# At most four transfers by index in a row on GpSimd, with all five engine sequences found anew

**Profiler page.** One profiled execution on the slowest core, in us unless ns is written; L12 is line 12 of the kernel. 1 busy time (PEld: TensorE's weight loads), 2 busy tenths in 40 slices (PEclk: granted clock), 3 DMA queues, 4 the chain that ended last, 5 costly groups with the idle time before them and its releaser, 6 DMA issues.

```text
span 1524.6 us, 41782 instructions
## 1 busy us (share of the span) xinstructions
PE 1324.5 (87%) x15198; PEld 1006.8 (66%) x15198; DVE 1150.1 (75%) x3641; ACT 809.9 (53%) x1312; POOL 674.3 (44%) x727
## 2 busy tenths in 40 slices
PE   5676897778977888888998799999999999999998
PEld 1243675566756666666776677777786676777776
DVE  3588789678757688879988577667698777786774
ACT  1154565535544455444555466677676646546662
POOL 0137647775556437757777432040322444320100
PEclk8588998999979999999999889899999987989999
DMA  9001322332143114222332221121110110000000
GB/s 283 1 15 56 95 85 87 102 84 71 59 121 103 55 52 117 73 58 62 109 94 82 73 85 43 30 69 40 45 37 10 30 36 20 20 19 5 14 11 22
DMA packets 128040, 94.24 MB, mean 62 GB/s; under 512 B 15723, under 2 KB 119302, under 8 KB 127590
## 3 DMA queue, kind: packets, MB, share of 16 engines
q1 hardware_dynamic: 109536, 56.72, 12.8%
q0 software_dynamic: 16384, 33.59, 7.6%
q10 hardware_dynamic: 1926, 1.27, 0.3%
HBM read 45.90 MB, written 45.61 MB: 60 GB/s over the span
## 4 chain that ended last, share of the span: by engine, by line
PE 56%; DVE 23%; ACT 10%; issue 6%; POOL 4%; DMA 1%; POOLq 0%; DVEq 0%; SPq 0%
PE bank L737 11%; PE bank L800 4%; PE bank L753 3%; PE bank L961 2%; PE bank L600 2%; PE bank L774 2%; PE sums L978 2%; POOL rows L1822 2%; DVE heads_store L1138 2%; PE bank L556 2%; PE bank L828 2%; POOL y_in L1839 2%; PE bank L587 1%; DVE heads_store L1218 1%; PE sums L992 1%
## 5 line engine op out<-in xcount | busy, mean ns | idle before, releaser
L1839 POOL DMA_INDIRECT y_in<-ys,r_result x256 | 275.3, 1075 | 84.1 <-issue 72.3
L1822 POOL DMA_INDIRECT rows<-store,r_slot x256 | 262.4, 1025 | 96.5 <-issue 73.0
L737 PE MATMUL bank<-u_xp_odd,w_hi 128*128 128x128 f16 x1216 | 140.1, 231 | 12.0 <-ACT u_xp_odd L1601 8.7
L737 PE MATMUL bank<-u_xp_even,w_hi 128*128 128x128 f16 x1216 | 135.6, 225 | 15.3 <-ACT u_xp_even L1601 9.6
L737 PE MATMUL bank<-u_xp_odd,w_lo 128*128 128x128 f16 x608 | 128.1, 228 | 0.0
L737 PE MATMUL bank<-u_xp_even,w_lo 128*128 128x128 f16 x608 | 123.6, 222 | 0.0
L737 PEld LDWEIGHTS bank<-u_xp_even,w_hi 128*128 x1216 | 83.5, 100 | 41.4 <-issue 22.7
L737 PEld LDWEIGHTS bank<-u_xp_odd,w_hi 128*128 x1216 | 88.1, 103 | 33.6 <-issue 16.1
L1791 POOL TENSOR_SCALAR ve_last<-mv_last 128x4 f32<-128x4 f32 x16 | 3.5, 220 | 207.7 <-DVE mv_last L1131 207.6
L1791 POOL TENSOR_SCALAR ve_head<-mv_head 128x4 f32<-128x4 f32 x48 | 12.4, 258 | 172.1 <-DVE mv_head L1131 170.2
L800 PE MATMUL bank<-w_packed,heads_store 128*128 128x128 f32 x512 | 82.6, 308 | 2.1 <-DVE heads_store L1448 1.5
(11 more groups left out here) (356 smaller groups left out, 3751.6 us busy)
## 6 DMA issues: line engine op xcount, KB each, us to landing
u_rows<-rows SPq DMA_DIRECT2D x304, 64.0 KB
ys<-u_y_even SPq DMA_DIRECT2D x38, 256.0 KB
ys<-u_y_odd SPq DMA_DIRECT2D x38, 256.0 KB
rows<-store,r_slot POOLq DMA_INDIRECT x256, 2.3
y_in<-ys,r_result POOLq DMA_INDIRECT x256
out_dram<-x SPq DMA_DIRECT2D x16, 256.0 KB, 2.3
x<-x_dram SPq DMA_DIRECT2D x13, 256.0 KB, 8.9
rows<-blank SPq DMA_DIRECT2D x48, 64.0 KB, 1.7
```

What stands on the lines that cost most here:

```text
L737: ins = pe.matmul(B[:, of_block[j]], of_expert(wp, e, 2 * part + which), s.xp[:, xp, of_block[j]], start=(n == 0 and j == 0), stop=(n == 2 ...
L1822: pool.indirect_dma_start(row_dram[g], bass.IndirectOffsetOnAxis(route.slot[g][:, i, t:t + 1].bitcast(U32), 0), rows[:, groups[g].first * ...
L1839: pool.indirect_dma_start(fetch.y[i][:, t, k, :], None, y_dram[g], bass.IndirectOffsetOnAxis(route.result[g][:, k, t0 + t:t0 + t + 1].bitc ...
```

**Old kernel.**

| what | before |
|---|---|
| time, median of 3 runs | 1514.48 us (1500.57 to 1528.5) |
| the profiled execution: its time, its span | 1526.35 us, 1524.6 us |
| granted TensorE clock, mean | 0.916 |
| busy PE, PEld, DVE | 1324.5, 1006.8, 1150.1 us |
| busy ACT, POOL | 809.9, 674.3 us |
| transfers by index: scatters, fetches | 256, 256 |
| between 100 and 900 us: busy PE, busy POOL, mean granted clock | 666 us, 501 us, 0.93 |
| chain of waits: share of the scatter's transfers | 2% |
| warming matmuls | 305 |

**Task.**

```python
    x = L0_attn_x
    x = x + 0.5 * _L0_ffn_ref(_layernorm(x, axis=-1), ...)
    x = x + _L0_attn_ref(_layernorm(x, axis=-1), ...)
    x = x + 0.5 * _L0_ffn_ref(_layernorm(x, axis=-1), ...)
    x = x + 0.5 * _L1_ffn_ref(_layernorm(x, axis=-1), ...)
    x = x + _L1_attn_ref(_layernorm(x, axis=-1), ...)
    x = x + 0.5 * _L1_ffn_ref(_layernorm(x, axis=-1), ...)
    return x
...
        idx = jax.lax.top_k(biased, TOP_K)[1]
        weights = jnp.take_along_axis(scores, idx, axis=-1) * ROUTE_SCALE
        cw = jnp.sum(jax.nn.one_hot(idx, E, dtype=x.dtype) * weights[..., None], axis=1)
        h1 = jnp.einsum('td,efd->etf', xt, w1) + b1[:, None, :]
        h3 = jnp.einsum('td,efd->etf', xt, w3) + b3[:, None, :]
        a = swiglu(h1 * h3)
        y = jnp.einsum('etf,edf->etd', a, w2) + b2[:, None, :]
        routed = jnp.einsum('te,etd->td', cw, y)
```

**Modification.** GpSimd's program now counts the transfers by index that it has issued since the last point at which it waited for a normalization's mean and variance. Before a fifth in such a run it waits until the fourth has landed, and then counts from zero again.

The strings of all five engines are new. GpSimd has the same 1,232 letters in another order, and VectorE, ScalarE and SyncE also have theirs in another order. TensorE's string grows from 1,746 to 2,429 letters, and all 683 that are added are "z": 988 in place of 305.

```diff
+RUN = 4
...
+class Run:
+
+
+    def __init__(self):
+        self.length, self.last, self.sent = 0, None, {}
+
+    def broken(self):
+        self.length = 0
+
+    def issued(self, semaphore):
+        self.sent[id(semaphore)] = self.sent.get(id(semaphore), 0) + 1
+        self.length, self.last = self.length + 1, (semaphore, 16 * self.sent[id(semaphore)])
+
+    def full(self):
+        return self.length == RUN
...
             "tensor": (
-                "pppppzzzzzzzppppppppzpppppcccaazzzzzzzzzzzzzzzzzzzzzzzzzzzzzzabbbaabbcaaarrrrbbbcbbzzzzzzzzzzzzzzzzz"
...
+                "ppzpppzzzzzzzpppppppppaazzzzzzaaappppcczzcbbbaazazbbcrrrzzzrbbzzbzzzzzzcbbzzzzzzzzzzzzzzzbcccaaazzbba"
...
             "pool": (
-                "bcaaaaaaaaasbbbbbbbbsccccccccssbbbbbbbbssssssaaaaaaaassccccccccssssssbbbbbbbbsaaaaaaaasccccccccsssss"
...
+                "cabaaaaaaaasbbbbbbbbssccccccccsssbbbbbbbbssssaaaaaaaassccccccccsssssbbbbbbbbssaaaaaaaaccccccccssssss"
...
         def pool_program(pool):
             on = Waiting(pool)
+            run = Run()
+
+            def room():
+                if run.full():
+                    on.wait_ge(*run.last)
+                    run.broken()
 
             def root(s, which, c, a, b):
                 on.wait_ge(*s.by_vector.at("mv", which, c))
+                run.broken()
...
                 for i in range(2):
+                    room()
                     pool.indirect_dma_start(
                         row_dram[g], bass.IndirectOffsetOnAxis(route.slot[g][:, i, t:t + 1].bitcast(U32), 0),
                         rows[:, groups[g].first * T + t, :, :].rearrange("p k d -> p (k d)"), None, bounds_check=spare - 1,
                         oob_is_err=False).then_inc(scattered[g], 16)
+                    run.issued(scattered[g])
...
+                room()
                 pool.indirect_dma_start(
                     fetch.y[i][:, t, k, :], None, y_dram[g],
                     bass.IndirectOffsetOnAxis(route.result[g][:, k, t0 + t:t0 + t + 1].bitcast(U32), 0),
                     bounds_check=groups[g].units * N - 1, oob_is_err=False).then_inc(fetched[i], 16)
+                run.issued(fetched[i])
```

More of the change, by code:

```diff
@@ L400, in build @@
             "tensor": (
-                "pppppzzzzzzzppppppppzpppppcccaazzzzzzzzzzzzzzzzzzzzzzzzzzzzzzabbbaabbcaaarrrrbbbcbbzzzzzzzzzzzzzzzzz"
-                "zzzzzzzzzzzbcccaaazbbabbbacccccaaarrrrrcccbbbbrrzrbaaazzzzzzzzzzzzzzzzzzabbbrrrrracccccaaauzwrrrrruz"
-                "ucccwbbbwuuuuwwwaaauwwcccbbuuuwzwzzzzwuucwuzzuwbbbcuauauwwcccwwrrrrrwaaauuuwzzzzzzzzzzzzzzzzzzwbbbuw"
-                "rrruaaabaawbrrrrruubbbaaacccwrrrrrccuwwuwuwzzzzwcccaaaauuauwwwrrrrrzuwurrraaawuuuuuwwaaaawawuuuawbbb"
@@ L405, in build @@
[L405 to L418, removed]
+                "ppzpppzzzzzzzpppppppppaazzzzzzaaappppcczzcbbbaazazbbcrrrzzzrbbzzbzzzzzzcbbzzzzzzzzzzzzzzzbcccaaazbba"
@@ new lines, in build @@
+                "bbbzaccczzzzzczzzcaaarrrrrbbbcccbrrrbaaazzzzzzzzzzzzzzzzabbbrrrrzzzrcccacaazzzzzazzczurrrrrwuzzucccz"
+                "zwwbbbuzzuuuwwwuaaawwcccbbuuuwwzuzzzzwzzzucwwcbbzzbauuuzzuzzzzzzzzzaucczzzzzzzcwzwwwwrrrrraazzzzauuu"
+                "wzzzzzzzzzzzwzzuzzzuwbbzbrrzzzzzzzzzzzraazaazzzzbzawrrrrzzzzzzzzzzzzrbuuaaabbzbwcczzzzzzcrrrrzzzzzzz"
+                "rczzuuuwwwzzzzzzzzcuzzzzuaaazzzawuwcczzcazzzzzzzzzzzzuuwzzzzzzwwzzwuuwaaazzzzzzuurrrrzrwzzzzzwwzuaaa"
+                "arrzrzawuuuwabbbzzbzzzauzzabzzzzzzauccczcbwwbcbazzauuwzzcbuzzcuuaazzabzbaazzcwzzzzzzzzzcaaabbzbuzuwz"
@@ new lines, in build @@
+                "zbcczzbwwzzuaaaaarrrrzrwzzwbbbawcccazzzzucawwzzwczzauzzzzzzzzzwcczcaauzzzzzzuwzuuwzzwaaazzzzzuawauzz"
+                "zzzzzzzzzzzuwrrrrraaawrrrwwwwuuuwuuzuuuwwwzwwuzzzuzzzzzuuwwzzzzuwuzzzuwwwwbbbbuzzuzzzzzzzzzzzzzzzubw"
+                "bzzzbwuzzzzzzzzzuzbzzuccczzcbaaazazzzzzwbzbcuwwuzzzzcbbbczzbwbzczzacwwuubbbwzzwuczzcazuzzwazzzzuwzzw"
+                "uuccczaucabbbzzzzbczzuzzuwzzzzzzzzzzwcccaawrrrrrbaaauzzzzuwzbabwzzzzaccczzczbcbaaauwzzzzwzzwbbuwzzzz"
+                "uzzzzczzzzzzzcwuzzzubbbczubzuaaaazzzzzczzzzzzzbwwccrrrrzzzzzzrzubbzzbzzzaawcczzzcauuwzczzzwzzaazzzcu"
@@ new lines, in build @@
+                "bbbzzzzbzuzzbaaubwwzzbcccwaaauuazbawbwuccczzzzcbbcaaaurrrrrwwczzcbbbuzzzwcwcbbwuurrzzrbbbaaaaucczazz"
+                "uwzzzzzzzzzzzwaawucczzczzwuuzzzzzazzccbbbbzzzzazzzzzwbcccaarrrrrzzzzzzzzzzzzzzzzzzzzzzzzzzzzzzbuwwuw"
+                "baazzzzazzzzzbzzzaazzzzzbuccczzzzzzcwaazzzazzzcbbuuzzuwcubbzzzzbczzzzzzzzzzzzuzzbbzzzzcaaaawwuuzzzzz"
+                "zczazzwczczzwbbzzzzbarrrrruwazzuccczzzzawzzwzzzzzwacuzzzzcuzzzzzuzwwucccuaazuwwwzzzwuuwuzuaazzzzauaz"
+                "zzauuwzzzzzzzzzzzzzzzzzzzwwrrrrraazzzzzzzzzzawzuuzzzzzzzzzuwuuuzzzzzurrzrwzzwzzwwzzzzwummmzzzzzzzzzz"
@@ new lines, in build @@
+                "zzzzzzmzzzzmzmuzuwwwnnnnmwwmnzmzzzztnnutwwzzzzwmmmmnzzzzzzzzuttzmzztnuttwwztzztztuutwwuzzzvmtttvvwvv"
+                "zmtzztumvuwmztuzzzututwnnnnzzznvwwlllwtlnzzuummmzmnttzzzzzzzzzvvtnvvtztlvlzzntlwuutlmtuwmooouwzwuzzv"
+                "zouuwmuvoovvvwowzuuzzzzvozztuzzzulllnnnnuwwlzwttztnltzztzzwltzzzzwztzzzzvwwlvlvvvuuzvmnmwuzuwooozwto"
+                "ozzzzzuwwnzzotzzzzommmzmzzzzuwzzuzotzzzzzztzztnmuunwwttttztzmvwwzmtmvvmnnnznvvtttvnntzzttzzzzttntlll"
+                "lzzlmmmzzzzzzzzzzmnttlmtnvvvlvttvttvvltnnnnmnmoooznvtoomvvvttzvnotttmllzzzzzlontlzttvlolnlvlvmmmmtmv"
@@ L419, in build @@
+                "vzmzvnnnntztmtmnntttzzzzzttooomtooottzzzvzzzznzztmmmmzzottvnvvzzvtotvztzzvntzmlllmvttvvltvlttvtlmnnn"
+                "znztzltnmlmoootozzzzzzzzzzzzzonotzzzzzzzzzzzztmmmzzzzmzzznotnttvnvvvtovtvtvmnnnntnllzzzlnnttlltntztz"
+                "mlnltmvvvvtvtltmooomttvotttovvvttovtovtolllvtztzllzzzzzzztttvvvlttvltvtlooovozotzzttvvvottvttovvvvvv"
+                "ovlllzzzzlloozzzzzolooloolopr"
             ),
             "vector": (
-                "pppppppppppppapbcpapbapccpbapabarabbrraabrccbbrabcbcacbcbabcbrbbcabraccarcbcrcaarbcrrararbcrcbbarrar"
@@ L422, in build @@
[L422 to L431, removed]
@@ L432, in build @@
-                "tmtttvvvvnnltmtltmtllttnnntmmnvttvnnlllvvvvtonlvotnnvttootttvvvvmmmllmttooonnntllmmvtonlllnmvntlnttm"
-                "mtvvvvtmmmottnnottmtmtootmttmvooottnnnvottvvvvlvlntntmmttvtnllttnvvvvotlllmmmonntlmmtmootmtttooonnnt"
+                "pppppppppabppcppaapbcppcbapaapapbarbbrrabrccbbrabcbcaccbbabcbrbcbabraccarcbcrrcaarrabrcabrcrcbbrarar"
+                "brbaaccrarbcrruubcaccuwwuacwwuuuacuwwwwuwbbbuuuubuccwwwwbwcaracbruuuuracwwwuwararbacwaruuuabrrurcara"
+                "brbuwwwabrbcarraarrwrbcawuuuucuacraawwwcwawuuucuuwwwarwraaarrwrrauuuurbbuwwwaaabccawawuuucarbbaubbuc"
@@ new lines, in build @@
+                "cababcacbauuuuabubacaabbaacwwwacbrwbawcrbbcrcaarbcwwwawrcawuuucaacuacuwwwaawcwauuuauaaurarrrrarawwww"
+                "rwwwwuuuuwwuuuuuuwwwwbwbuuuuuwwwbwcwcraauuubbubcbubawwwbbbwbwccbbuuucucbbubccbaawwwwwcbbccabuuuucuww"
+                "wcawbcaracwrcacuuuraarucarabbuccbwwwabcawabawbccbaababbcuuuuuwwwbccawwbrbcuuurcrbbccurrcaauacbabbwww"
+                "accawbwaccbbaauuubacauubaccrabcbwwwabrwbbarccrawuuucbbacrucraucwwwbbbrbcabwrbaawccacuuucuubawwwbaccr"
+                "acacrwraacrbbawcbabuuubcabcuaabaawwwubbrccabwbcauuuwcubaucbrcbrcaarbccbrwwwcacwauuuawmmcauuccwwwcraw"
@@ new lines, in build @@
+                "cnuuuwauanuawwwawuuuuwaaurrrrararawwwuuuuwwuuuurrwwwmwuunwmmwwwmmmwnnwmtmtmtmttnnnuuutmmnnwwwttuuwtt"
+                "ntwtnttvtvuuummmvvvvttluumwwwmtmwwtlnnvttmlltuuututvnnnttvvvvunolllnwwwotlmmwwtnuuuunuvoovooowwwwuuu"
+                "vvvvultuowltttlltnnttwwwwwtvlllvluuuuvvvvmmmoumotmwwwwmwootmooottuuutuuotnnnmmttnwwwwtwntnvtntmmmtvm"
+                "tmtvvvvttlnnmttltmlltttnnntmmnvttvnlllntvvvvnovolnnttvtootttvvvvmmmllmttooonnntllmmvtonlllnmvntltntm"
+                "mtvvvvtmmmottnnottmtmtmootttmvooottnnnvotvvvvltvlntntmmttvnlltttnvvvvotlllommmnntlmmtmootmtttooonnnt"
@@ L437, in build @@
             "scalar": (
[L438 to L451, removed]
+                "ppppppppppppppaaabbccaaabcbbrcbcaaaabbbbcbabbbaccccarrrrracccbbbbcbaaaabarrrrrrrrbccccbaaaccrrrrrcub"
@@ new lines, in build @@
+                "bbbuwcuwwuwbaaaauuuwccccwauwwucbwbuuuwwbuucwwcwcuuarrrrrauuawuwwwwuuaaaabbbbuuwabwrrrrrrrrauaccccwbb"
+                "aburrrrrwcwucuuuccwaaaawuawawauwuuuwwwwarrrrrwuuuwuwuaaaaaawuawbbbbbbuaawubuccccccwbbaaaucuuccwbbbaa"
+                "auuuaaawabbbubwwbcccrrrrrrrrbbwuaaaaaaacccwwwwcaaucwcwucaaauwuwwuuaaaauwuaaarrrrruwwwwwwwuuuuwwuuuuu"
+                "wwwwuwuuwuuwwwuwubbbbbbuwubwubbuuwwccccccaaaaaabbbwcbbbuwbuccbubbwawwwucccuwuuwucccwaawuwcucrrrrrrrr"
+                "cbbbbbbcaaauwuuwbaaawuabbwaccccccaacwubbbwuwwbbbuuwccwbuurrrrrbubbwaaaaaacccuuacccwaacuwwwccucbbbbbb"
@@ new lines, in build @@
+                "baaauubbuwaaaaawuarrrrrwwbbbuccccccacwubbbbccuwuwwbbwbcccwuaaaaaaauuwcccuuwaawcucccbbbbbbrrrrrrrrwwb"
```

(31 more changed lines are left out.)

**After the run.** Slower: a run takes 6.5% more time than it did.

The kernel takes 1608.93 us (median of 10 runs, 1596.01 to 1616.75) where the kernel before takes 1521.85 us (median of 10 runs, 1500.57 to 1529.64): 87 us more by the medians. The ratio is 1.0649, with a 95% interval of 1.0597 to 1.0701; it leaves out runs of the kernel before that were over 1.5% longer than its shortest (1500.57 us), and so lies above the ratio of the two medians, 1.057.

The account below looks back on a forecast made before the run. The prediction took TensorE, by its order of work more than its busy time, to bound the kernel where GpSimd works by index. It summed 1514 + 15 + 45 - 22 = 1552 us, with a range of 1505 to 1610 us.

Parts of the forecast that it names:

- 15 us for the waits: On GpSimd: 85 waits, 110 us in all, mostly absorbed as it is busy 501 of 800 us; 15 us reach the end.
- 45 us for the delay by warming matmuls: On TensorE: 683 more at 0.149 us, 102 us, partly delaying ready work as idle time is scattered; 45 us reach the end.
- -22 us for the clock that they give back: On TensorE, 100 to 900 us: granted clock rising from 0.93 to 0.96 over 666 us of matmul, about 22 us saved.
- The length of a pause: On GpSimd, before a fifth transfer: at most 1.3 us, landing 2.3 us after issue less an instruction of about 1.0 us.
- The strongest way to the other side: Warming falls nearly all into idle time, clock up five hundredths over first 900 us: -35 us matmul, +10 us waits, 1485 us.

Follow-up runs that it names:

- the thinned kernel: The kernel after with its waits, but 305 of its 988 warming matmuls, taken out evenly: 1613.71 us, ratio 1.0583 against the kernel before.

**Why the prediction was right in its direction and wrong in its size.**

The forecast was 1552 us, 38 us above the kernel before; the kernel took 1608.93 us, 87 us above it. The main cause is the pause: GpSimd stops until the transfer that it has just issued has landed. The same pauses put into the kernel before, and nothing else, made it 109 us slower (1527.31 to 1636.59 us). The second cause is the new order of the real steps. On the same chip, with the warming matmuls kept at 305, the new order without pauses made the kernel 37 us slower (1564.77 us), and the pauses on top of it 49 us more (1613.71 us). In the new order the pauses therefore cost less than half of what they cost in the old one: with pauses it is 23 us faster than the old order (1613.71 against 1636.59 us).

The prediction added 15 us for the waits, 45 us for the delay by warming matmuls and -22 us for the clock that they give back, and nothing for the order. Measured, these are 49 us for the waits, about 0 us for both of the warming terms together, and 37 us for the order: 86 of the 87 us. The direction came out right partly by luck, as 23 of the forecast 38 us were the warming's and did not come. The two steps that cost the forecast its size are the waits that reach the end, and the order.

- **The length of a pause: wrong by a factor of two.** The prediction had at most 1.3 us, by taking 2.3 us from issue to landing from the start of an instruction of 1.0 us. The trace has 2.45 us in each of 79 pauses, counted from the instruction's end, 193 us in place of 110. The number of pauses was nearly right (85 by the letters). The Trainium skill, "DMA: Bandwidth & Descriptors", section "Anatomy of one DMA — SWDGE (gpsimd) path", gives a transfer on this path about 2.0 us of fixed cost plus its bytes over 436e3 in microseconds, and puts most of the fixed cost down to the confirmation that the last byte has landed; for 64 KB that is an estimate of 2.15 us. The trace agrees to within 0.3 us, if it is counted from the end of the instruction.
- **How much of it reaches the end: the first step that failed.** The prediction let all but 15 us be absorbed, as GpSimd was busy for only 501 of 800 us and its scatter held 2% of the chain of waits. Measured, the kernel lost half of the paused time in the old order (109 of 214 us, and 34 of 71 us with a pause after each eighth transfer), and about a quarter in the new one (49 of 184 us with 305 warming matmuls). The idle time was read as room, and much of it is none. Between 100 and 900 us the kernel before has GpSimd idle for 299 us. Of these, 117 us are the gaps of 0.30 us ahead of the transfers themselves, and another 117 us are waits for VectorE's means and variances. No pause falls inside such a wait, since it ends a run; it can only take up what was lost ahead of it. Over the whole kernel such waits shrink only from 610 to 552 us when the pauses come into the old order: they take up 58 of the 214 us. Pauses fall where transfers stand in line, and there, at least in the stretch below, GpSimd set the pace already in the kernel before. Its chain of waits (start, us, what) reads over 9 us:

```profile
299.07 1.00 POOL y_in L1839
300.06 0.30 issue
300.37 1.00 POOL y_in L1839
301.37 0.30 issue
301.67 1.02 POOL rows L1822
302.69 0.31 issue
303.00 0.99 POOL rows L1822
303.99 0.30 issue
304.30 1.18 POOL y_in L1839
305.47 0.30 issue
305.78 1.39 POOL rows L1822
307.17 0.31 issue
```

Between 300 and 400 us the transfers by index hold some 24% of the kernel's chain and "issue" 16%, where over the whole kernel GpSimd holds 4% and "issue" 6%. The 0.30 us ahead of each transfer stand as "issue" and not as GpSimd, so that GpSimd's 4% of the chain understated it. With the pauses in the old order the landings stand in the chain (same columns, two of them):

```profile
331.59 2.29 DMA rows<-store,r_slot
...
338.63 2.64 DMA y_in<-ys,r_result
```

In all, 66 of the 84 pauses with 181 us are in that chain. The kernel became only 109 us longer, so a pause in the chain doesn't count whole. Why the new order loses less by the same pauses wasn't tested.

- **The warming matmuls: mis-sized, 23 us net in place of 3.** Without pauses, 988 against 305 of them make 1567.48 against 1564.77 us. The two sides are both seen: the warming matmuls hold 165 in place of 70 us of TensorE's busy time, and all others 1201 in place of 1254 us, with a granted clock of 0.950 against 0.931. The time comes out nearly in balance. With the pauses the thinned kernel took 1613.71 us and the full one 1608.93 us.
- **The order of the real steps: the second step that failed, as it had no term at all.** It costs 37 us without pauses. The prediction took all that work as fixed in number and so as free. The profiles show where the loss lies: without pauses and with 305 warming matmuls the last scatter starts at 908.8 us in place of 861.7 us, and from there to the end the two kernels need 657 and 663 us. Ahead of a scatter GpSimd waits 47.9 us in the new order for VectorE's slots and weights, 22.2 us in the old one; that this is a cause of the loss isn't shown. Which exchange of steps does it wasn't tested.

The strongest way to the other side, 1485 us by a higher clock, didn't come: the clock rose from 0.916 to 0.941, and without pauses it gave back about what the warming took. That sum was also off by 4 us: 1514 - 35 + 10 is 1489.

**What to carry to other kernels.**

A limit on transfers in flight is to be made by waiting for the one that lies the limit's number back, each place in flight with a semaphore of its own, and not by stopping until the newest has landed: four in flight cost nothing here (ratio 1.0004), and stopping after each fourth cost 109 us. To price a wait put into an engine that issues in order, look up in the chain of waits whether that engine stands in it at the very places where the wait will be, with its "issue" time counted in, and ask what stands in line behind it on the same engine. Its mean idle share misled here: 15 us were forecast from it and 49 us came. A change that comes with a new order of everything needs a term for the order; here it was 37 us beside 49 us for the pauses.

**What the runs showed of the hardware.**

- A transfer by index of 64 KB took 1.0 us as an instruction on GpSimd, with 0.30 us ahead of the next, and was waited for until some 2.5 us after the instruction's end. By that, an estimate is that (1.0 + 2.5) / 1.3, some three, are under way at full pace. Under a limit of four by four semaphores in turn, the waits put down to a landing averaged 0.32 to 0.37 us, about the gap that is there anyway.
- The Trainium skill, "DMA: Bandwidth & Descriptors", section "Why a DMA increments its semaphore by 16 and not by 1", says that two transfers in flight on one semaphore can fulfil each other's count, and asks for one semaphore per place in flight. The kernel with four in flight is built so; no run here shows what a shared one would do.
- With 988 warming matmuls in place of 305 the time changed by 3 us without pauses (0.2%, inside the intervals), while the mean granted clock of the profiled executions went from 0.931 to 0.950. A higher clock in the profile is not by itself a shorter kernel.
